# Bias and border terms of the logits: two stacked products of 258 columns in place of four of 129

**Profile.** How to read it: one execution, slowest core, us unless ns; L and a number is a source line. 1 busy time by engine, 2 the same in 40 slices (tenths; PEclk the granted TensorE clock), 3 DMA queues, 4 the chain that set the end, 5 groups by cost and what they waited for, 6 DMA issues and landing times. The chain is left out here.

```text
span 2319.9 us, 52400 instructions
## 1 busy us (share of the span) xinstructions
PE 2078.6 (90%) x14280; PEld 1653.3 (71%) x14280; DVE 1997.0 (86%) x9892; ACT 1680.9 (72%) x3960; POOL 1331.2 (57%) x1381
## 2 busy tenths in 40 slices
PE   5899999999999999998998989999998988899981
PEld 4788888887878787676766667665677666677771
DVE  6788888889999999998888798877899988999993
ACT  2688888888788888866556765557776756788882
POOL 3566666640777777256774276771466652255576
PEclk9999999999999999999999999999999989999996
DMA  6887777765666665355887557886555545555562
GB/s 117 156 224 207 208 220 205 219 200 157 178 186 191 184 192 172 120 167 174 253 232 213 167 175 212 245 237 194 149 179 157 160 141 154 147 181 177 172 206 60
DMA packets 563584, 422.64 MB, mean 182 GB/s; under 512 B 82484, under 2 KB 490464, under 8 KB 563295
## 3 DMA queue, kind: packets, MB, share of 16 engines
q1 hardware_dynamic: 518959, 330.25, 49.5%
q0 software_dynamic: 43904, 88.44, 14.6%
q10 hardware_dynamic: 432, 0.60, 0.1%
HBM read 225.91 MB, written 194.74 MB: 181 GB/s over the span
## 5 line engine op out<-in xcount | busy, mean ns | idle before, releaser
L990 POOL DMA_INDIRECT er<-u,slot_rows x588 | 567.3, 965 | 433.0 <-issue 306.3
L466 ACT ACTIVATE ob<-zb,fbias,ri 128x128 f32<-128x128 f32 x784 | 320.7, 482 | 2.9 <-DMA out_rows<-ob 2.9
L1092 POOL DMA_INDIRECT out_rows<-hT,logit_c x196 | 193.6, 988 | 175.1 <-issue 172.6
L1003 POOL DMA_INDIRECT found_rows<-table_d,chunk_i x196 | 185.2, 945 | 185.2 <-ACT r L1444 63.4
L990 POOL DMA_INDIRECT er<-in_x,src_all x196 | 187.7, 958 | 122.2 <-issue 36.1
L743 DVE SCALAR_TENSOR_TENSOR g1T<-bseg,g1T,bank 128x128 f32<-128x128 uint8 x567 | 196.2, 346 | 45.1 <-PE bank L1340 20.4
L990 POOL DMA_INDIRECT er<-in_x,dst_all x196 | 194.7, 993 | 64.0 <-issue 46.5
L558 DVE TENSOR_SCALAR x<-yb,mv,ri 128x128 f32<-128x128 f32 x784 | 223.9, 359 | 0.0
L432 ACT ACTIVATE xT<-bank 128x512 f32<-128x512 f32 x196 | 116.2, 593 | 144.4 <-PE bank L366 140.7
L380 PEld LDWEIGHTS bank<-ws_s,h2T 128*128 128x128 f32 x1568 | 211.1, 195 | 8.9
L393 PE MATMUL bank<-w2a_s,xT 128*128 128x128 f32 x1568 | 211.3, 279 | 0.7 <-DVE ri L539 0.7
(11 more groups left out here) (251 smaller groups left out, 5547.1 us busy)
## 6 DMA issues: line engine op xcount, KB each, us to landing
xr<-in_x SPq DMA_DIRECT2D x196, 256.0 KB
u<-e SPq DMA_DIRECT2D x196, 256.0 KB
out_rows<-ob SPq DMA_DIRECT2D x196, 256.0 KB
hs_d<-er SPq DMA_DIRECT2D x147, 256.0 KB
u<-r SPq DMA_DIRECT2D x98, 256.0 KB, 3.7
hr<-hs_d SPq DMA_DIRECT2D x98, 256.0 KB
bseg<-seg_d SPq DMA_DIRECT2D x147, 128.0 KB
msg_d<-mrow SPq DMA_DIRECT2D x49, 256.0 KB
```

The source lines that it names most:

```text
L466: op = nc.scalar.activation(ob[:, k, j, :], zb[:, u % 4, j, :], ACT.Identity, scale=ri[:, u % 4, 0, j:j + 1], bias=fbias[:, u % 4, j:j + 1])
L990: gp.indirect_dma_start(er[:, t % 4, j, 0:D], None, rows, bass.IndirectOffsetOnAxis(ids[:, t * J + j:t * J + j + 1], 0)).then_inc(done[t % ...
L1003: gp.indirect_dma_start(found_rows[:, k, j, :], None, table_d, bass.IndirectOffsetOnAxis(chunk_i[:, PAIR * r + j:PAIR * r + j + 1], 0)).th ...
L1092: gp.indirect_dma_start(out, bass.IndirectOffsetOnAxis(scat_all[:, t * J + j:t * J + j + 1], 0), hT[:, t * T + j * P:t * T + (j + 1) * P], ...
```

**Old kernel.**

- time, median of 3: 2319.74 us (2319.23 to 2326.05)
- the profiled execution's own time: 2321.69 us
- its span in the profile: 2319.9 us
- PE (TensorE matmul) busy: 2078.6 us (90%)
- PEld (TensorE weight load) busy: 1653.3 us (71%)
- DVE (VectorE) busy: 1997.0 us (86%)
- ACT (ScalarE) busy: 1680.9 us (72%)
- POOL (GpSimd) busy: 1331.2 us (57%)
- mean granted TensorE clock: 0.975 of full

**Task.**

```python
def _transformer_conv(x, src, dst, Wq, bq, Wk, bk, Wv, bv, Ws, bs):
    q = x @ Wq + bq
    k = x @ Wk + bk
    v = x @ Wv + bv
    skip = x @ Ws + bs
    logits = jnp.sum(q[dst] * k[src], axis=-1) * (1.0 / jnp.sqrt(d))
    m = jax.ops.segment_max(logits, dst, num_segments=n)
    e = jnp.exp(logits - m[dst])
    z = jax.ops.segment_sum(e, dst, num_segments=n)
    alpha = e / jnp.maximum(z[dst], 1e-16)
    agg = jax.ops.segment_sum(alpha[:, None] * v[src], dst, num_segments=n)
    return agg + skip
```

**Change tried.**

`ends` keeps, per buffer, two blocks of 128 columns in place of four. Chunks 0 and 2 have their masks in rows 3 to 5 and chunks 1 and 3 in rows 6 to 8; the border terms of a chunk lie in the same rows of `fixes`, and the other half of those rows stays zero. One product then serves two chunks, 258 columns with the masks of both in its weights. SyncE fills this with two transfers per tensor and tile in place of one, each of every other chunk.

```diff
-        ends = sb("ends", [ROWS, 2, T], BF16)
+        ends = sb("ends", [ROWS, 2, J // 2, P], BF16)
...
+        def pair_part(rows, m):
+
+            return rows.rearrange("r (q m f) -> r q m f", q=J // 2, m=2)[:, :, m]
...
-                        sp.dma_start(ends[FIX:2 * FIX, k, :], tail_d[:, t * T:(t + 1) * T].broadcast_to([FIX, T])).then_inc(
-                            fix_in[k], 16)
-                        sp.dma_start(fixes[FIX:2 * FIX, k, :], fix_d[l][:, t * J * (D + 1):(t + 1) * J * (D + 1)]).then_inc(
-                            fix_in[k], 16)
+                        for m in range(2):
+                            sp.dma_start(ends[(m + 1) * FIX:(m + 2) * FIX, k], pair_part(tail_d[:, t * T:(t + 1) * T].broadcast_to(
+                                [FIX, T]), m)).then_inc(fix_in[k], 16)
+                            sp.dma_start(pair_part(fixes[(m + 1) * FIX:(m + 2) * FIX, k], m),
+                                         pair_part(fix_d[l][:, t * J * (D + 1):(t + 1) * J * (D + 1)], m)).then_inc(fix_in[k], 16)
...
-                        pe.wait_ge(fix_in[k], slot_count(in_slot(2, k, l, 32), t, k, 2, 32))
+                        pe.wait_ge(fix_in[k], slot_count(in_slot(2, k, l, 64), t, k, 2, 64))
...
-                        for j in range(J):
-                            nc.tensor.matmul(ps[j // 2][:, j % 2, :], ends[:, k, j * P:(j + 1) * P],
-                                             fixes[:, k, j * (D + 1):(j + 1) * (D + 1)], start=j % 2 == 0, stop=False)
+                        for n in range(2):
+                            nc.tensor.matmul(bank[3 + n][:, 0:2 * (D + 1)], ends[:, k, n, :],
+                                             fixes[:, k, n * 2 * (D + 1):(n + 1) * 2 * (D + 1)], start=True, stop=False)
```

**Estimate beforehand.** It took TensorE as close to its limit but not alone, with VectorE and GpSimd's gathers also pacing. Of 2 to 9 us saved over 147 tiles it counted 3 us, with SyncE's transfers absorbed: 2317 us, range 2307 to 2326.

**Effect.** Change in run time: -0.29%.

The changed kernel took 2315.34 us (median of 9, 2311.88 to 2317.59) against 2322.28 us for the kernel before in the same runs (2318.05 to 2327.42): a ratio of 0.9971, 95% interval 0.9961 to 0.9982. The mean of the three ratios is 0.9975, which is 5.7 us of 2320. The kernel became faster, by about a quarter of a per cent.

What follows compares the result with a forecast made beforehand.

Steps and rivals of the forecast that it cites:

- the products gain next to nothing: Bias products: two of 258 columns need 0.39 to 0.40 us against 0.40 for four, giving back at most 0.02 us per tile.
- the next weight load can hide: Next group's first weight load on TensorE can hide behind a product twice as long, perhaps 0.05 us more per tile.
- the 2 to 9 us that were counted: Product and weight-load savings together: 0.01 to 0.065 us on each of 147 tiles.
- half or more of it keeps nothing: Gather-paced and VectorE-paced tiles, half or more, keep nothing of the 2 to 9 us; 3 us are counted.
- waits for other engines: TensorE still waits for VectorE around the three layers' tiles, 13.1 us ahead of these products; gather-paced and VectorE-paced tiles keep nothing.
- tiles paced by GpSimd's gathers: Fused stretch: gathers run back to back, 5.0 us per tile, so a shorter product is simply a longer wait.
- SyncE's idle time: Two more transfers per tile, some 0.6 us ahead of the store, should come out of SyncE's 2.0 us wait per tile.
- The feared case: Delayed stores hold gathers back 0.5 us each in some 40 tiles: 20 us later less 3, 2337 us; slower chance 0.17.

**Why the prediction was right, and which term was too small.**

The main cause of the gain: on each of 147 tiles, TensorE's float32 logit products need their first weights loaded, and that load starts with the last of the small bias products ahead of it. With two products of 258 columns the last starts 0.12 us after the first, with four of 129 it started at 0.18 us, and the float32 group shrank from 1.11 to 1.05 us. Over the layers its busy time fell from 169.0 to 160.4 us. The kernel went from 2322.28 to 2315.34 us, a ratio of 0.9971 (0.9961 to 0.9982), and over three measurements 0.9975. With the small products cut so that a short one stands last, the float32 group took 1.11 us again and the gain was gone, whether there were four (1.0004, 0.9992 to 1.0017) or three (1.0000, 0.9987 to 1.0013, and 1.0003, 0.9989 to 1.0017). With a long one last and three in all, the float32 group was as short as in the changed kernel, but only about 0.1% of the time was gained (0.9992, 0.9980 to 1.0004, and 0.9989, 0.9977 to 1.0001). So a long last product is needed for the gain; by itself it brought 2.2 of the 5.7 us in the mean, and each of the two measurements allows for nothing. Why two products end 3.5 us sooner than three, with the same float32 group, is not explained, and that the earlier load is the whole of the gain is not shown. By the share of added TensorE time that reached the end when the pair was issued twice (0.35 to 0.40), the 10.2 us that TensorE was relieved of would bring some 4 us, an estimate that lies between the 2.2 and the 5.7.

The Trainium skill describes this overlap on the page "TensorE: Matmul & The Clock Gate", section "Step-by-step: what each phase is for": the next weights are loaded while the current matmul runs. The trace agrees, with a limit: the float32 load beside the last small product starts only with that product's start (both at 1184.27 us in the kernel before, 1181.37 and 1181.38 us in the changed one), and with 129 columns to hide behind the group takes 0.06 us longer than with 258.

Point by point:

- **That the columns stay and so the products gain next to nothing** was right: 0.39 us for the pair where 0.39 to 0.40 were forecast, and 60.1 to 58.5 us in all, 0.01 us per tile of 512 edges.
- **That the next weight load can hide, for perhaps 0.05 us per tile** was right in kind and somewhat small: 8.6 us over 147 tiles are 0.06 us. Together TensorE was relieved of 10.2 us, above the upper end of the 2 to 9 us that were counted.
- **That half or more of it keeps nothing, and 3 us remain** is the term that was mis-sized. The share is near half (5.7 of 10.2 us), but it was taken of the middle of the range and not of its top, so the forecast was 2317 us, some 3 us off the old time of 2319.74. The measured difference was 6.9 us in the first runs (0.29% by their ratio) and 5.7 us in the mean. That 2315.34 us still lies so close to 2317 is in part luck: the kernel before took 2322.28 us in those runs, 2.5 us more than the forecast started from.
- **That much of the time saved on TensorE becomes waits for other engines** was right. Of the 10.2 us some 2 to 6 did: TensorE's waits for VectorE were 80.3 us in the kernel before (83.0 to 83.5 us in the kernels with a short product last) and 84.9, 85.3 and 86.9 us in three profiles of the changed one. With the bias products left out, by estimate 34 us of TensorE's time, the kernel took 2311.19 us (0.9958, 0.9940 to 0.9977), some 4 us less than the changed one, and those waits rose to 102.8 us; part of the rest of the 34 us was lost to a lower clock (mean granted 0.971 against 0.975 for the kernel before in the same runs): the unchanged float32 products took 166.5 in place of 160.4 us. With the pair issued twice, 34 us more, it took 2327.24 us, 13.8 us more than the changed one. That tiles paced by GpSimd's gathers keep nothing was not tested apart; VectorE's wait for them was 24.2 us before and 28.7 us after.
- **That the two added transfers per tile come out of SyncE's idle time** was right. With the new transfers and the old four products the kernel stood at 1.0004 of the one before. The four waits that had been SyncE's longest shrank by 97.9 us, 0.67 us per tile, where 0.6 us of added issue was estimated. The feared case, late stores that hold the gathers back by 20 us, did not come: GpSimd's gathers waited 78.7 us in all for that store in the kernel before, and 68.1 us in the changed one (58.7 to 72.2 us over all profiles with the new transfers).

**What to carry to other kernels.**

Merging small products that stream the same columns saves little in the products themselves: four in a row followed each other every 0.06 us, and two took 0.39 us where four took 0.40. Look instead at what follows: where the next group began with a weight load, that load started with the last product ahead of it, and the group was 0.06 us shorter behind a long one than behind a short one. So try the longest product last; with three products that order was worth about 0.1% of this kernel's time. And ask how much of a saving reaches the end where engines pace each other: here some 5.7 of the first 10 us did, and between nothing and 8 of 34 more.

**What had not been expected of the hardware.**

- The order of the same three small products changed the time of the group behind them: 1.05 us with the one of 258 columns last, 1.11 us with it first, with the same columns and loads.
- Savings and additions weigh differently: 34 us less on TensorE gave some 4 us (between nothing and 8), 34 us more cost 13.8 us. Part of the difference is the clock: with the work left out the mean granted clock was 0.971, with the work doubled 0.976, as in the changed kernel. Why it was lower there is not shown.
- Two kernels whose float32 groups agree within 0.2 us in their profiles (160.4 and 160.5 us) were 0.15% apart in the mean of their ratios (0.9975 with two small products, 0.9990 with three). No row read here shows where, and where the two were timed on one chip their intervals overlap (0.9969 to 0.9990 and 0.9977 to 1.0001).
